# Cross probabilities made row-wise from one fp32 score product, normalised and transposed by TensorE; plain fp32 for the output products

### What is the reference?

```python
def _L0_xattn_ref(inputs_q, inputs_kv, Wq, bq, Wk, bk, Wv, bv, Wo, bo):   # H, HD = 16, 64
    q = einsum('bqm,mhd->bqhd', inputs_q, Wq) + bq
    k = einsum('bkm,mhd->bkhd', inputs_kv, Wk) + bk
    v = einsum('bkm,mhd->bkhd', inputs_kv, Wv) + bv
    q = q / sqrt(HD)
    attn = softmax(einsum('bqhd,bkhd->bhqk', q, k), axis=-1)
    out = einsum('bhqk,bkhd->bqhd', attn, v)
    return einsum('bqhd,hdm->bqm', out, Wo) + bo

x = x + _L0_xattn_ref(_layernorm(x), ctx_1024, ...)          # stage 1
h = self_attention(_layer_norm(_layernorm(x), ...), wq, bq, wk, bk, wv, bv, wo, bo)   # stage 2: 16 heads of 16
...                                                          # stage 3: top-2 of 8 experts
```

### What does the change do?

The cross scores are made once, by plain fp32 matmuls from unsplit Q and K (`pe_X1`), with queries in rows. VectorE takes the row maximum, ScalarE makes the exponential with that as a bias per row and writes the row sum beside it, VectorE takes the reciprocal, and GpSimd multiplies the rows by it (`norm_p`). `pe_XT` transposes the probabilities with TensorE, and ScalarE and VectorE each copy one head of them to SBUF. `pe_XAV` is turned round: V is the stationary operand, and the transposed probabilities are the moving one, two heads in two column groups, so that its result is already transposed; ScalarE copies it to SBUF, and `pe_XOT` goes away. The products with Wo, swq, swk, swv and swo become plain fp32, without splitting either operand. Some evictions move between ScalarE and VectorE (K, and the transposed output of self attention), and all four engines' job lists are put in a new order. Scores of heads 0 to 3 of entry i + 1 are made at the end of pass i, the rest in pass i + 1.

```diff
-        Wos = pair("Wo", [P, HT, D])
-        swqs, swks, swvs, swos = (pair(n, [P, KD, D]) for n in ("swq", "swk", "swv", "swo"))
-        QT, KT = pair("QT", [P, HT, S]), pair("KT", [P, HT, S])
-        Vx = sa("Vx", [P, TT, H, HD + 1])
...
+        OT = sa("OT", [P, HT, S])
+        q_parts, k_parts = pair("q_parts", [P, KD, S]), pair("k_parts", [P, KD, S])
+        PN = sa("P_rows", [P, 2, 2, TT, S])
+        PT = sa("PT", [P, 6, TT * S])
...
+        def project_f32(pe, job, lhs, rhs):
+
+            for j in range(2):
+                for k in range(KD):
+                    last = pe.matmul(bank(dense(job))[:, j, :], lhs[:, k, j * P:(j + 1) * P], rhs[:, k, :],
+                                     start=k == 0, stop=k == KD - 1)
+            last.then_inc(dense_full[dbank[job]], 1)
...
+        def x1_batch(i, t):
+            return i + 1 if t < 2 else i
+
         def pe_X1(pe, i, t):
-            b = i + 1
+            b = x1_batch(i, t)
             if not has(b):
                 return
             if t % 2 == 0:
-                pe.wait_ge(*has_hi(f"q{t // 2}", i))
-                pe.wait_ge(*has_hi(f"k{t // 2}", i))
+                pe.wait_ge(*is_free(f"q{t // 2}", b - 1))
+                pe.wait_ge(*is_free(f"k{t // 2}", b - 1))
             for s in range(2):
                 wait_before(pe, scores_free[s], S_USE[s].upto(f"X{t}", i))
             for q in range(TT):
+                at = slice(q * P, (q + 1) * P)
                 for s, rows in enumerate(ROWS):
-                    last = pe.matmul(bank(Sn[s])[:, q, :], QT[0][rows, t, q * P:(q + 1) * P], KT[0][rows, t, :],
-                                     start=True, stop=True)
+                    last = pe.matmul(bank(Sn[s])[:, q, :], QT[rows, t, at], KT[rows, t, :], start=True, stop=True)
                     if q == TT - 1:
                         last.then_inc(scores_full[s], 1)
...
-        def pe_X2(pe, i, t):
+        def pe_XT(pe, i, p):
             if not has(i):
                 return
-            if t == 0:
-                pe.wait_ge(scores_free[0], S_USE[0].upto("negx", i - 1))
-            if t % 2 == 0:
-                pe.wait_ge(*is_free(f"q{t // 2}", i - 1))
-                pe.wait_ge(*is_free(f"k{t // 2}", i - 1))
+            pe.wait_ge(p_norm, i * GX + p + 1)
             for s in range(2):
-                wait_before(pe, scoresT_exp[s], ST_USE.upto(f"X{t}", i))
-            for k in range(TT):
-                at = slice(k * P, (k + 1) * P)
-                for kp, qp in ((0, 0), (1, 0), (0, 1)):
-                    for s, rows in enumerate(ROWS):
-                        pe.matmul(bank(Sp[s])[:, k, :], KT[kp][rows, t, at], QT[qp][rows, t, :],
-                                  start=kp + qp == 0, stop=False)
-                for s, rows in enumerate(ROWS):
-                    last = pe.matmul(bank(Sp[s])[:, k, :], pick_x[rows, t:t + 1].to_broadcast([64, P]), mT[rows, :],
-                                     start=False, stop=True)
-                    if k == TT - 1:
-                        last.then_inc(scoresT_full[s], 1)
+                wait_before(pe, scoresT_free[s], ST_USE.upto(f"X{p}", i))
+            for s in range(2):
+                for k in range(TT):
+                    for q in range(TT):
+                        last = pe.transpose(Sp[s][:, k * S + q * P:k * S + (q + 1) * P],
+                                            PN[:, p % 2, s, q, k * P:(k + 1) * P], ident[:, :])
+                last.then_inc(scoresT_full[s], 1)
...
-        def pe_XAV(pe, i, p, hh):
-            b, h = i, 2 * p + hh
+        def pe_XAV(pe, i, p):
+            b = i
             if not has(b):
                 return
-            if h == 0:
+            if p == 0:
                 for job in ("v00", "v10"):
                     pe.wait_ge(*is_free(job, i - 1))
-                if first(b):
-                    pe.wait_ge(vx_ones, 1)
-            if h == H // 2:
+            if p == GX // 2:
                 for job in ("v01", "v11"):
                     pe.wait_ge(*is_free(job, i))
-            if hh == 0:
-                wait_some(pe, xo_norm, b * GX + p)
-            pe.wait_ge(scoresT_exp[hh], ST_USE.upto(f"X{p}", i))
-            o = Op[0][:, 0:TT * 2 * (HD + 1)].rearrange("p (q a c) -> p q a c", q=TT, a=2)
-            for q in range(TT):
-                for k in range(TT):
-                    last = pe.matmul(o[:, q, hh, :], PT[:, hh, k * S + q * P:k * S + (q + 1) * P], Vx[:, k, h, :],
+            wait_some(pe, ot_ready, b * GX + p)
+            for s in range(2):
+                pe.wait_ge(scoresT_free[s], ST_USE.upto(f"X{p}", i))
+            for k in range(TT):
+                for s, rows in enumerate(ROWS):
+                    last = pe.matmul(Op[0][rows, 0:S], Vx[:, k, 2 * p + s, :], PT[:, s, k * S:(k + 1) * S],
                                      start=k == 0, stop=k == TT - 1)
-            last.then_inc(x2_av, 1)
+                    if k == TT - 1:
+                        last.then_inc(x2_av, 1)
...
-        def pe_XOT(pe, i, n):
-            job = f"XOT{n}"
-            if not has(i):
-                return
-            wait_dense(pe, job, i)
-            pe.wait_ge(xo_norm, i * GX + 2 * n + 2)
-            for j in range(2):
-                for q in range(TT):
-                    t = 2 * n + j
-                    last = pe.transpose(bank(dense(job))[:, j, q * P:(q + 1) * P], O[:, q, t * P:(t + 1) * P],
-                                        ident[:, :])
-            last.then_inc(dense_full[dbank[job]], 1)
-
         def pe_XO(pe, i, q, half):
             if not has(i):
                 return
             if q == 0 and half == 0:
                 wait_dense(pe, "XOm", i)
-                pe.wait_ge(*is_free("XOT1", i))
+                pe.wait_ge(ot_ready, i * GX + GX // 2)
                 if first(i):
-                    pe.wait_ge(w_lo, 4)
+                    pe.wait_ge(ld_self, 80)
             if q == 0 and half == 1:
-                pe.wait_ge(*is_free("XOT3", i))
+                pe.wait_ge(ot_ready, i * GX + GX)
             for t in range(half * HT // 2, (half + 1) * HT // 2):
-                last = three(pe, bank(dense("XOm"))[:, q, :], OT, Wos, lambda m: m[:, t, q * P:(q + 1) * P],
-                             lambda m: m[:, t, :], t == 0, t == HT - 1)
+                last = pe.matmul(bank(dense("XOm"))[:, q, :], OT[:, t, q * P:(q + 1) * P], Wos[:, t, :],
+                                 start=t == 0, stop=t == HT - 1)
             if q == 1 and half == 1:
                 last.then_inc(dense_full[dbank["XOm"]], 1)
...
-                pe_project(pe, job, swqs if job == "P2q" else swks, nT, 0)
-                return
-            for t in range(TT):
-                for k in range(KD):
-                    last = three(pe, bank(dense(job))[:, t, :], nT, swvs, lambda m: m[:, k, t * P:(t + 1) * P],
-                                 lambda m: m[:, k, :], k == 0, k == KD - 1)
-            last.then_inc(dense_full[dbank[job]], 1)
+                    pe.wait_ge(ld_self, 80)
+            if job == "P2v":
+                project_f32(pe, job, tf, swvs)
+            else:
+                project_f32(pe, job, swqs if job == "P2q" else swks, tf)
...
+            def x_exp(i, t):
+                b = x1_batch(i, t)
+                if not has(b):
+                    return
+                r = t % 2
+                for s in range(2):
+                    act.wait_ge(x_max_done, b * H + 2 * t + s + 1)
+                    if t >= 2:
+                        act.wait_ge(scoresT_full[s], ST_USE.upto(f"X{t - 2}", i))
+                    elif has(i):
+                        act.wait_ge(scoresT_full[s], ST_USE.upto(f"X{t + 6}", i))
+                    h = 2 * t + s
+                    for q in range(TT):
+                        last = act.activation(PN[:, r, s, q, :], bank(Sn[s])[:, q, :], ACT.Exp, bias=nm[:, q, h:h + 1],
+                                              accum_out=den[:, r, 2 * s + q:2 * s + q + 1])
+                    last.then_inc(scores_free[s], 1)
+
+            def xt_out(i, p):
                 if not has(i):
                     return
-                for s in range(2):
-                    act.wait_ge(scoresT_full[s], ST_USE.upto(f"X{p}", i))
-                    wait_some(act, x2_av, i * H + 2 * p - 1 + s if not first(i) or p else 0)
-                    act.activation(PT[:, s, :], Sp[s][:, :], ACT.Exp, scale=XS).then_inc(scoresT_exp[s], 1)
+                act.wait_ge(scoresT_full[0], ST_USE.upto(f"X{p}", i))
+                wait_some(act, x2_av, (i * GX + p) * 2)
+                act.activation(PT[:, 0, :], Sp[0][:, :], ACT.Copy).then_inc(scoresT_free[0], 1)
+
+            def ot(i, p):
+                if not has(i):
+                    return
+                act.wait_ge(x2_av, (i * GX + p) * 2 + 2)
+                act.activation(OT[:, p, :], Op[0][:, 0:S], ACT.Copy).then_inc(ot_ready, 1)
...
-            def qk_lo(i, kind, n):
```

(179 more changed lines are left out.)

422 lines of the change are left out of this document (157 added, 265 removed), and 6 rows, old and new, of the table DENSE.

### Where does the old version spend its time?

One profiled execution on the slowest core, in us unless ns is written; L12 is line 12 of the kernel. 1 busy time (PEld: TensorE's weight loads), 2 busy tenths in 40 slices (PEclk: granted clock), 3 DMA queues, 4 the chain that ended last, 5 costly groups with the idle time before them and its releaser, 6 DMA issues.

```text
span 1912.3 us, 39123 instructions
## 1 busy us (share of the span) xinstructions
PE 1699.9 (89%) x14311; PEld 1479.9 (77%) x14311; DVE 1046.2 (55%) x2510; ACT 833.6 (44%) x1675; POOL 478.2 (25%) x508
## 2 busy tenths in 40 slices
PE   4898999999999999999999999998765299999996
PEld 4788787878777787878778787877643299999996
DVE  4446564656566565655656575654542455545542
ACT  2333435344443535344443534444222276656652
POOL 2000010202102020201101020210211377767773
PEclk8899999999999999999998999999865599999998
DMA  5003112121313112121312212131230434444431
GB/s 150 8 16 78 56 40 73 29 68 29 83 25 75 55 39 72 28 66 28 86 44 51 60 36 72 18 79 40 51 78 6 124 89 92 94 91 94 93 51 23
DMA packets 125227, 114.27 MB, mean 60 GB/s; under 512 B 30272, under 2 KB 120256, under 8 KB 125120
## 3 DMA queue, kind: packets, MB, share of 16 engines
q1 hardware_dynamic: 108736, 95.93, 19.6%
q0 software_dynamic: 16384, 16.86, 5.4%
HBM read 69.89 MB, written 42.60 MB: 59 GB/s over the span
## 4 chain that ended last, share of the span: by engine, by line
PE 78%; DVE 6%; ACT 6%; issue 5%; DMA 2%; SPq 1%; POOL 1%; DVEq 0%; ACTq 0%; POOLq 0%
PE dense L356 11%; PE attn_out L521 10%; PE dense L357 9%; PE dense L358 9%; PE scoresT L477 5%; PE attn_out L538 4%; PE scoresT L498 3%; DVE self_neg_max L1280 3%; PE scores L420 3%; PE scores L437 2%; PE attn_out L356 2%; PE attn_out L357 2%; PE attn_out L358 2%; ACT PT L960 2%; PE dense L562 2%
## 5 line engine op out<-in xcount | busy, mean ns | idle before, releaser
L521 PEld LDWEIGHTS attn_out<-Vx,PT 128*128 128x128 f32 x2048 | 250.6, 192 | 35.3 <-issue 15.0
L521 PE MATMUL attn_out<-Vx,PT 128*128 128x65 f32 x2048 | 272.7, 277 | 4.8 <-ACT PT L951 3.0
L1272 DVE TENSOR_REDUCE neg_max<-scores 128x2 f32<-128x512 f32 x256 | 164.4, 684 | 123.1 <-PE scores L420 123.0
L1676 POOL TENSOR_SCALAR by_tile<-mv_x_n 128x2 f32<-128x2 f32 x32 | 7.0, 218 | 892.9 <-DVE mv_x_n L1191 892.9
L951 ACT ACTIVATE PT<-scoresT 128x512 f32<-128x512 f32 x256 | 138.7, 594 | 162.3 <-PE scoresT L480 162.3
L1280 DVE TENSOR_REDUCE self_neg_max<-scores 128x2 f32<-128x512 f32 x256 | 164.4, 684 | 69.7 <-PE scores L437 68.8
L960 ACT ACTIVATE PT<-scoresT 128x512 f32<-128x512 f32 x256 | 138.9, 596 | 69.2 <-PE scoresT L498 69.0
L1620 DVE TENSOR_TENSOR Hl<-hid,Hh 128x512 fp32r<-128x512 f32 x128 | 85.9, 691 | 139.6 <-ACT Hh L1144 138.2
L1797 POOL DMA_INDIRECT out_rows<-ys,idx x64 | 114.7, 1792 | 53.9 <-DVE ys L1636 36.8
L477 PE MATMUL scoresT<-QT_hi,KT_hi 64*128 64x256 f32 x512 | 85.8, 318 | 35.4 <-ACT PT L960 35.0
L920 ACT ACTIVATE KT_hi<-dense,bkc 128x256 fp32r<-128x256 f32 x128 | 53.7, 470 | 131.4 <-PE dense L358 131.4
(11 more groups left out here) (291 smaller groups left out, 5307.1 us busy)
## 6 DMA issues: line engine op xcount, KB each, us to landing
self_q_rows<-transposed SPq DMA_DIRECT2D x96, 128.0 KB
self_k_rows<-transposed SPq DMA_DIRECT2D x96, 128.0 KB
self_q<-self_q_rows SPq DMA_DIRECT2D x64, 192.0 KB, 3.6
self_k<-self_k_rows SPq DMA_DIRECT2D x64, 192.0 KB, 4.4
w1s<-in_L_ffn_w SPq DMA_DIRECT2D x8, 1024.0 KB, 4.9
w2s<-in_L_ffn_w SPq DMA_DIRECT2D x8, 1024.0 KB, 7.9
xt<-in_x SPq DMA_DIRECT2D x16, 256.0 KB
ct<-in_ctx SPq DMA_DIRECT2D x16, 256.0 KB, 2.9
```

The lines of the kernel that those rows point to most:

```text
L521: last = pe.matmul(o[:, q, hh, :], PT[:, hh, k * S + q * P:k * S + (q + 1) * P], Vx[:, k, h, :], start=k == 0, stop=k == TT - 1)
L1272: dve.tensor_reduce(nm[:, :, P // 2 * s + t], bank(Sn[s]), AX_X, ALU.max, negate=True).then_inc(scores_free[s], 1)
```

### What were the times without the change?

| what | value |
|---|---|
| median of three runs | 1906.85 us |
| the profiled execution's own time | 1914.07 us |
| its span in the profile | 1912.3 us |
| TensorE matmul busy | 1699.9 us (89% of the span), 14311 instructions |
| TensorE weight load busy | 1479.9 us (77%) |
| VectorE busy | 1046.2 us (55%) |
| ScalarE busy | 833.6 us (44%) |
| GpSimd busy | 478.2 us (25%) |
| chain that ended last | TensorE 78%, VectorE 6%, ScalarE 6%, issue 5% |
| mean granted TensorE clock | 0.934 of full speed |

### What was expected?

TensorE, busy 187 of 200 us, was taken to set the pace; per entry 39.5 us removed against 37.6 us added, saving 30 to 60 us in all plus a little, gave 1855 us, between 1795 and 1915 us.

### Did it help?

The edit saved 5.5% of the run time.

| | before | after |
|---|---|---|
| median | 1906.85 us (1906.79 to 1914.78) | 1804.17 us (1802.7 to 1809.37) |
| the profiled execution's own time, and its span | 1914.07 us, 1912.3 us | 1802.7 us, 1800.9 us |
| mean granted TensorE clock | 0.934 | 0.955 |

The ratio is 0.9447, with a 95% interval of 0.9414 to 0.9481: the kernel became faster by 5.5%, about 105 us. One further execution of before (6516.63 us) was disturbed and is left out of the ratio and of the median.

What follows compares the result with a forecast made beforehand.

Steps and rivals of the forecast that it cites:

- The list of TensorE's steps: TensorE's matmuls and transposes per batch entry: the plain sum saves 2 to 4 us per entry, 30 to 60 us in all.
- a little more: Unsized further gain from weights no longer split at the start and from VectorE, without subtractions, releasing score banks sooner.
- room to spare: In the pipelined part, VectorE and ScalarE were said to have 40 to 55% to spare.
- The rival: In score matmuls, fp32 pairs on half arrays don't overlap: 115 us more, ending near 1970 us; chance of slower 0.18.
- Added work: TensorE per entry: fp32 pairs for scores and values 14.4 us, 64 transposes 8.8, 32 plain products 14.4; together 37.6 us.
- Removed work: TensorE per entry: both old score products, old value product, sixteen output transposes and 96 fp32r projection products; together 39.5 us.
- the second score product: Removed from TensorE per entry: eight rounds of eight pairs of 64-row fp32r matmuls, a pair every 0.12 us, 7.7 us.
- the split products: Removed from TensorE per entry: 96 fp32r products of the output and self projections, at 0.12 us each, 11.5 us.
- The plain form: Output and self projections on TensorE: 32 plain fp32 products take 14.4 us per entry, 3 us more than split.
- The long chain: The longer chain through GpSimd has two rounds of about 10 us each to finish, so it was expected to be hidden.

Runs made afterwards that it cites:

- the turned kernel: The kernel before with plain fp32 output and self projections and the value product turned round, without row sums and division, scores still made twice: 1863.81 us, ratio 0.9757.

### Why was the prediction right, and where it fell short?

**The direction and the ground were right.** The kernel was forecast at 1855 us, by a sum of TensorE's steps, and took 1804.17 us, near the lower end of the stated range of 1795 to 1915 us. The list of TensorE's steps was to shrink by 2 to 4 us per pass and shrank by 2.4 us at the full clock. The pass itself fell by 3.8 us, from 83.45 to 79.66 us, because 1.4 us of idle time went with it. When each plain product was replaced by three fp32r ones of rounded operands in the new kernel, saving 2.2 us of TensorE per pass, the pass fell by 2.0 us and the kernel took 1779.26 us: TensorE's list does set the pass.

**The main cause of the outcome has two parts.** The smaller is TensorE's shorter list, 2.4 us per pass, some 39 us for 16 entries by estimate. Its largest item is the value product: with 65 moving columns the probabilities had to be loaded as weights for each product, 15.3 us per pass, and turned round it takes 8.2 us; with that turn alone, row sums left out, the kernel took 60 us less by the ratios (1863.81 us) than with the plain products alone (1922.24 us). The whole list shrank only by 2.4 us per pass, because the transposes of the probabilities cost 7.6 us and the plain products 2.4 us more than their split form. The larger part is that TensorE waited less and lost its clock less often. Of 111.4 us between the two profiled executions, the start gave 29 us, a clock that fell less 20 us (time at 1.2 GHz in passes 2 to 14 fell from 61.4 to 3.4 us), and idle time in these passes 16 us (64.5 to 49.0 us). In these passes the waits for VectorE's row maxima fell from 16.2 to 2.0 us, and those for the exponentials or copies that empty the banks of the transposed scores from 42.4 to 23.6 us, while waits for two other tiles (`O` and `self_out_T`) rose by 14 us. Without this part the turned value product is worth far less: with the turn and the plain products, but all scores still made column-wise as well and in the old order, those passes held 95 us of idle time and 89 us at the lower level, 44 us of the idle time behind VectorE's row maxima.

**The step that fell short is the one that called the rest "a little more".** The prediction gave the start and VectorE's earlier release of the score banks no number, and it did not count the clock, although the stretch it quoted showed 0.97. Start, clock and idle time together were worth 65 us. Passes 15 and 16 and the experts gave another 12 us, which no run explains.

- VectorE's low parts. Unsplit Q and K alone, in the kernel before, gave 25 us (1890.20 us): 10 at the start and 19 in passes 2 to 14, all of it clock, as the full-clock pass stayed at 83.4 us. The prediction took 60% busy for room to spare. With 3.9 us of VectorE work per pass put back into the new kernel, in front of row maxima, it took 31 us more by the ratios (1840.29 us), though nothing waited for that work's result. Part of this can be VectorE's own wait for ScalarE's Q ahead of that work, 28 us over the whole kernel. Nor is the sum of VectorE's work what counts: the turned kernel keeps it busy for 46.1 us per pass and waits for it, the new kernel 49.8 us and hardly does.
- Order. With plain products, the turn, and Q and K in one step, the kernel still took 1849.34 us, with 90 us of idle time. What is left to the new kernel, 41 us, comes while TensorE's list for the scores grows by 3.8 us per pass. It is the row-wise scores together with the new order, the row sums, and the evictions that changed their engine. Before, all maxima of the next entry had to be there before its first transposed score, and four of the eight rounds stood in the last third of the pass, among the self-attention scores; after, only two of eight are made ahead, and the start lacks six rounds. No run separated these, so how they share the 41 us stays open.
- The start. The prediction put its small gain to weights that are no longer split. With the plain products alone the start took 201.8 us against 202.3 us, so that is not it; unsplit Q and K gave 10 us. Before, the first transposed score product began at 63.9 us of the span, after all eight rounds of maxima; after, the first transpose of probabilities began at 44.2 us, after two.

**The rival was wrong.** If fp32 matmuls on half the array did not overlap, the kernel was to end near 1970 us. The trace shows that they do: four fp32 products of 256 columns take 1.92 us on the whole array, 1.06 us as pairs in two row halves and 1.02 us as pairs in two column halves. That bears out what the Trainium skill says in TensorEngine Tiling (Array Packing), section Theoretical Speedup, of dimensions up to 64: up to twofold.

**Sizes, where luck helped.** Added work was forecast at 37.6 us and measured at 39.6 us: a plain product takes 0.47 to 0.48 us, not 0.45, and a pair 0.51 to 0.54 us; transposes took 0.12 us, the low end. Removed work was forecast at 39.5 us and measured at 42.6 us: the second score product took 9.1 us and not 7.7, as the first of its four part products and the one that adds the maximum took 2.4 and 2.9 us against 1.9 us for each of the other two; the split products took 12.7 us and not 11.5. The two errors nearly cancel, and the other jobs' steps, which grew by 0.7 us, take up the rest. The plain form was said to cost 3 us per pass and costs 2.2 to 2.4 us. Alone in the old kernel it cost 14 us in all: a full-clock pass grew by 1.7 us, and the clock returned part of that (61 to 24 us at the lower level).

**The long chain was hidden, as forecast.** GpSimd needs 0.92 us for each of 32 blocks of rows per pass, 30 us of 80, and TensorE waited for it once, for 1.0 us.

### What carries over to other kernels?

Where an engine's fixed list sets the pace, price the change by its steps from start to start, and then price the waits and the clock of the same stretch as terms of their own: here they were more than half of the gain. Before a saving on the busiest engine is booked, look at what that engine will wait for at the place where its work is removed; the turned value product and its dropped transposes, by themselves, made TensorE's list 9.1 us shorter per pass, 118 us in 13 passes at the full clock, and those passes became only 51 us shorter; waits, mostly for another engine's reductions, and the lower clock took the rest. And an engine that is 60% busy need not have room in front of a reduction that frees a bank: what matters is where in its list the work stands, and what that work itself waits for.

### What did the hardware show that was not expected?

- The clock. In the kernel after, TensorE ran without a fall from about 193 to 1223 us of the span, with an average of 3.8 us of idle time per pass. The sum of idle time doesn't tell when it falls. In the kernel before, TensorE waits nearly alike in every pass: 1.2 and 0.8 us for the exponentials in mid-pass, 0.8 us for row maxima near the end. Yet in passes 3 to 11 the clock fell in every other one only, there at both places, for 3.4 and 6.8 us. In the turned kernel, with waits of 1.6 and 1.4 us close together near the end, it fell in each of the 13 passes, for 6.8 us. With VectorE's work put back into the new kernel (1840.29 us) the idle time was 5.7 us per pass, with one wait of 1.8 us near the end, and the clock fell in four of the 13. What decides between these cases stays open. 64 transposes per pass did not pull it down. The Trainium skill says in TensorE: Matmul & The Clock Gate, Part 4: PE-mode transpose, that the upper level does not engage for transposes; here they stand in groups of eight between matmuls, and the clock stays up, so for this mix the measurement decides.
- Transposes in fp32 are cheap: 0.12 us each for 128x128, one instruction, while an fp32 product of 256 columns takes two instructions of 0.23 to 0.24 us.
- The row sum that ScalarE writes beside an exponential is an instruction of its own in the profile, 210 ns for each of 512, after exponentials of 478 ns:

```profile
L892 ACT ACTIVATE P_rows<-scores,neg_max 128x256 f32<-128x256 f32 x512 | 235.6, 478 | 158.3 <-DVE neg_max L1197 158.3
L892 ACT ACTIVATION_READ_ACCUMULATOR P_rows<-scores,neg_max 128x1 f32 x512 | 107.5, 210 | 0.0
L1657 POOL TENSOR_SCALAR P_rows<-P_rows,rcx 128x256 f32<-128x256 f32 x512 | 465.1, 924 | 358.6 <-DVE rcx L1213 358.6
```

The last line is GpSimd's scaling of the rows: 924 ns for 128x256. VectorE is slower beside it: its own scaling of a 128x256 tile between SBUF tiles (`tn` from `xt`) took 540 to 571 ns in the 28 of 32 cases in which GpSimd was scaling rows at the time, and 407 to 413 ns in the other four.
